# Two edge stages of a graph network: the order of the norm's work in the second, and the loop of the first written out

## The edit

The generator's order in the second edge stage is new: at the start of a step what is left of the statistics is finished, then the factors of the next group (N) and the row statistics of the group after it form one stream. The first seven gaps of a step stay empty (`QUIET`), and each later gap takes one piece. Before, the factors began at the second tile, and at the last tile half the statistics were issued in a run. On ScalarE the Relus stand ahead of the vector scalings. In the first edge stage the hardware loop becomes straight code.

```diff
-            if layer == 1:
-                for g in range(STEPS + DEPTH - 1):
-                    body(groups(g, 0), units_before(g), kinds_at(g), g < STEPS - 1, first(g + 1))
-                return
-            for g in range(LOOPED.start):
-                body(groups(g, 0), units_before(g), kinds_at(g), True, first(g + 1))
-            with run.Fori(0, len(LOOPED)) as i:
-                body(groups(i, LOOPED.start), i * U + units_before(LOOPED.start), KINDS, True, KINDS[0])
-            for g in range(LOOPED.stop, STEPS + DEPTH - 1):
-                body(groups(g, 0), units_before(g), kinds_at(g), False, first(g + 1))
+            for g in range(STEPS + DEPTH - 1):
+                body(groups(g, 0), units_before(g), kinds_at(g), g < STEPS - 1, first(g + 1))
...
                         if layer == 1 and "A" in kinds:
+                            if norm and (kind, j) in RELU_AT[kinds] and kinds == "BA":
+                                relu(at["N"], RELU_AT[kinds][kind, j])
                             for n in VECTORS_AT[kinds].get((kind, j), ()):
                                 vectors(at["A"], n)
-                            if norm and (kind, j) in RELU_AT[kinds]:
+                            if norm and (kind, j) in RELU_AT[kinds] and kinds == "A":
                                 relu(at["N"], RELU_AT[kinds][kind, j])
...
-                    pieces = row_stats(t, 1)
+                    pieces, QUIET = row_stats(t, 1), 7
 
                     def body(at, base, kinds, norm, ahead):
                         nonlocal pieces
+                        gaps = 0
+
+                        def more():
+                            nonlocal gaps
+                            gaps += 1
+                            if gaps > QUIET:
+                                next(pieces, None)
+
+                        straight(pieces)
+                        if norm:
+                            pieces = row_factors(t, at["N"])
+                            if at["N"] + 1 < STEPS:
+                                pieces = chain(pieces, row_stats(t, at["N"] + 1))
                         for j in range(EG):
-                            if norm and j == 1:
+                            if kinds == "A" and j == EG - 1:
                                 straight(pieces)
-                                pieces = row_factors(t, at["N"])
-                            if norm and j == EG - 1 and at["N"] + 1 < STEPS:
-                                if kinds == "A":
-                                    straight(pieces)
-                                rest = row_stats(t, at["N"] + 1)
-                                for k in range(K // 2):
-                                    next(rest)
-                                pieces = chain(pieces, rest)
-                            tile(t, at, j, kinds, lambda: next(pieces, None))
+                            tile(t, at, j, kinds, more)
                         if not norm:
                             straight(pieces)
```

## The computation

```python
h = jnp.maximum(_layernorm(x, axis=-1), 0.0)          # whole row, then Relu
x = x + _L1_gnn_ref(h, ...)
# inside, before the message:
s, v = _eq_ln(node_input, ln1_w0, ln1_b0, ln1_w1)      # scalars (64) and vectors (32 x 3) apart
ms = src_s[edge_src] + dst_s[edge_dst]
mv = src_v[edge_src] + dst_v[edge_dst]
```

## The kernel as it stood

| | before |
|---|---|
| time, median of three | 3371.01 us (3369.76 to 3374.76) |
| profiled execution, span in the trace | 3370.5 us, 3368.4 us |
| VectorE busy, share of the span | 2986.7 us, 89% |
| TensorE busy | 2468.4 us, 73% |
| ScalarE busy | 2202.5 us, 65% |
| 600 to 800 us (first edge stage): TensorE, VectorE busy, of 200 us; granted clock | 200.00 us, 195.40 us; 1.00 |
| 1800 to 2000 us (second edge stage): the same | 147.91 us, 188.87 us; 0.92 |

### Its profile

The page is one execution under the profiler, slowest core; times in us unless marked ns, Lnnn a source line. Parts: engine busy times, 40 slices in busy tenths (PEclk is TensorE's granted clock), DMA queues, the critical chain, the costliest instruction groups (busy, mean ns, idle before and its releaser), DMA issues. The chain is left out here.

```text
span 3368.4 us, 77921 instructions
## 1 busy us (share of the span) xinstructions
PE 2468.4 (73%) x16926; PEld 2167.2 (64%) x16926; DVE 2986.7 (89%) x15269; ACT 2202.5 (65%) x6676; POOL 1534.0 (46%) x1308
## 2 busy tenths in 40 slices
PE   1000699999999588874777777776476479999998
PEld 0000599999998577754666666665366457777776
DVE  7999799999999888867999999998888678888885
ACT  3888577777777344444666666665244378888885
POOL 1444555555553488874455544452377501111111
PEclk9999999999999799997999999998688889999999
DMA  4887433332331255541111111110255466666663
GB/s 175 323 320 299 140 94 94 94 95 86 95 94 60 38 70 68 69 59 50 48 51 51 51 49 48 50 51 26 100 165 162 123 182 148 160 146 160 146 144 52
DMA packets 156526, 373.64 MB, mean 111 GB/s; under 512 B 42298, under 2 KB 85338, under 8 KB 145552
## 3 DMA queue, kind: packets, MB, share of 16 engines
q1 hardware_dynamic: 66640, 249.49, 21.5%
q0 software_dynamic: 89664, 121.73, 19.6%
HBM read 210.91 MB, written 167.15 MB: 112 GB/s over the span
## 5 line engine op out<-in xcount | busy, mean ns | idle before, releaser
L939 PE MATMUL e_tp<-weights_all,e_normed 128*128 128x128 f32 x1176 | 202.6, 283 | 566.8 <-DMA e_normed<-table_g,dst 345.1
L939 PEld LDWEIGHTS e_tp<-weights_all,e_normed 128*128 128x128 f32 x1176 | 145.2, 150 | 607.6 <-issue 537.4
L992 ACT COPY e_turned<-e_tp 128x384 f32<-128x384 f32 x980 | 468.4, 478 | 75.9 <-PE e_tp L939 54.8
L1532 POOL DMA_INDIRECT out<-a_rows,row x196 | 310.5, 1584 | 131.9 <-ACT a_rows L1608 106.6
L1781 POOL DMA_DIRECT2D out<-f_o x98 | 83.5, 852 | 598.8 <-DVE f_o L1836 590.1
L912 POOL DMA_INDIRECT e_rows<-out,src x196 | 199.2, 1016 | 333.7 <-ACT weights_l L1031 149.1
L1608 ACT COPY a_rows<-a_out 128x160 f32<-128x160 f32 x394 | 115.7, 294 | 342.3 <-DMA out<-a_rows,row 185.9
L912 POOL DMA_INDIRECT e_normed<-table_g,src x196 | 201.7, 1029 | 245.9 <-PE e_tp L939 221.9
L1564 PE MATMUL a_out<-weights_l,a_turned 128*128 128x160 f32 x788 | 205.8, 345 | 133.5 <-ACT a_turned L1603 131.1
L1535 POOL DMA_INDIRECT table_agg<-a_rows,row x196 | 197.1, 1006 | 166.0 <-ACT a_rows L1608 119.6
L1564 PEld LDWEIGHTS a_out<-weights_l,a_turned 128*128 128x128 f32 x788 | 128.4, 204 | 191.1 <-ACT a_turned L1603 180.7
(11 more groups left out here) (319 smaller groups left out, 9901.7 us busy)
## 6 DMA issues: line engine op xcount, KB each, us to landing
n_x<-in_x SPq DMA_DIRECT2D x28, 1120.0 KB, 7.4
out<-n_x SPq DMA_DIRECT2D x28, 1120.0 KB, 4.1
table_g<-n_g SPq DMA_DIRECT2D x28, 1120.0 KB, 4.9
table_agg<-e_fill SPq DMA_DIRECT2D x49, 640.0 KB
q_x<-out SPq DMA_DIRECT2D x49, 640.0 KB
f_x<-out SPq DMA_DIRECT2D x49, 640.0 KB, 3.9
f_agg<-table_agg SPq DMA_DIRECT2D x49, 640.0 KB, 5.7
out<-f_o POOLq DMA_DIRECT2D x98, 320.0 KB
```

The costliest lines, as they stand in the source:

```text
L939: last = nc.tensor.transpose(tp[:, slot, c * P:(c + 1) * P], src[:, c * P:(c + 1) * P], w["ident"])
L992: nc.scalar.copy(turned[:, KINDS.index(kind), j % RING], tp[:, slot, 0:3 * P]).then_inc(tp_moved, 1)
L1532: dma = nc.gpsimd.indirect_dma_start(table, to, rows[:, i % EG], None, bounds_check=bound, oob_is_err=False, compute_op=ALU.add)
```

## Measured

The kernel now needs 1.1% less time.

The changed kernel takes 3333.62 us (median of four runs, 3331.10 to 3336.11), against 3370.53 us before: a ratio of 0.9886, 95% interval 0.9871 to 0.9901. The profiled executions differ by 39.4 us (spans of 3368.4 and 3329.0 us).

The account below looks back on a forecast made before the run. VectorE was taken to set the second edge stage's pace. From 3371 us, 30 us for that stage and 6 us for the first were subtracted, giving 3335; the forecast was 3336 us, range 3318 to 3358.

Parts of the forecast that it names:

- an earlier message for VectorE: Second edge stage: factors finished about a tile sooner, so VectorE's message wait, 25.9 us in the profiled window, mostly goes.
- late factors make a late message: Second edge stage: the message is late because the norm's factors are; ScalarE waits 64.3 us for them.
- ScalarE's and TensorE's waits should mostly go: Second edge stage: ScalarE's 64.3 us wait for factors and TensorE's 142.8 us for normed rows should mostly vanish.
- The gather stall: Second edge stage: VectorE waiting for gathered rows; 0.2 to 0.3 us of stall a step was kept.
- the strongest way to a slower kernel: Second edge stage: VectorE stalls on unfinished gather or Relus, 0.6 us a step beyond the gain, +29 us; slower overall 0.09.
- the forecast gain of 0.6 to 0.7 us a step: Second edge stage: VectorE's idle time falls by this much a step, over 48 steps about 30 us.
- No less work: Second edge stage: the change gives VectorE no less work; its own time is 15.3 us a step.
- what happens at the loop's end: First edge stage: writing the loop out saves 0.1 to 0.2 us in 47 iterations, about 6 us.
- The instruction fetch: First edge stage, loop written out: the added instruction fetch is small beside the data that move.

## Looking back

### Why the prediction was right, and where it was not

The prediction said 3336 us, 30 us from the second edge stage and 6 from the first. Measured were 3333.62 us; by the trace the second stage gave 34.2 us and the first 6.9.

**The main cause, an earlier message for VectorE, was named and holds.** VectorE sets the pace of the second stage, and its largest wait was the one for the message of a step's first tile. Over 1600 to 2200 us its waits for messages went from 27.0 to 10.2 us, and none of those left is at the first tile. Over the same stretch all of VectorE's listed idle time went from 37.0 us in 37.1 steps to 15.6 us in 38.9 steps, from 1.00 to 0.40 us a step; times 48 steps that is 29 of the 34 us.

**Why the message was late was only half seen.** The prediction took it that late factors make a late message, step by step. The link between is TensorE's clock. Before the change TensorE stood idle for some 3 us at the turn of each step, waiting for the rows that the factors scale. In 27 of the 37 steps from 1600 to 2200 us the granted clock was then 0.58 to 0.67 over the next 4.1 us; where it was 0.58, TensorE did 20 matmuls in place of 32. VectorE waited for the message in 25 of these 27 steps, and in none of the 10 whose clock stayed at 1.00, though the factors were as late there. The test was to change nothing but this: 20 idle transposes ahead of TensorE's wait in the old kernel brought the clock to 1.00, left the factors as late as before (ScalarE still waited 62.9 us for them), and took the second stage from 802.1 to 752.0 us and the kernel to 3324.5 us. The change shortens the pause at the step's turn to 1.0 to 1.2 us, and the clock behind it stayed at 1.00 in all 39 steps. It does not keep the clock up everywhere: at the third tile it fell in 18 of the 39, and the waits that are left stand behind these.

**Which of two moves makes the factors come in time was not told apart.** The prediction named both together: the factors begun in the first tile, and the statistics put behind them. With the start of the factors moved back to the second tile, and all else as in the change, ScalarE waited only 1.3 us for the factors (64.3 before) and the clock at the step's turn stayed at 1.00, so the rest of the change was enough for that. Even so 18.6 of the 34.2 us were lost: 24.9 us of message wait stood at the third tile, behind the low clock there, and why this wait is longer than in the change is not shown.

**"ScalarE's and TensorE's waits should mostly go" was too much for TensorE.** ScalarE's wait for the factors went, but TensorE's for the normed rows fell only from 142.8 to 104.6 us: it fell at the step's turn and rose from 1.01 to 1.65 us at the third tile. The Relus, now ahead of the vector scalings on ScalarE, are the reason for that rise: with the old order of the two put back the pause was 1.01 us again and the kernel took 3320.0 us, 13.6 us less, with a second stage of 758.4 us. TensorE's wait for transposed data that ScalarE copies rose too, from 13.6 to 46.3 us, and the Relus' old place did not lower it (51.0 us). The prediction did not price the Relus. VectorE's new stream by itself is thus worth about 44 us in that stage (802.1 to 758.4), of which the Relus' new place gave about 10 back.

**The gather stall was overpriced.** The prediction kept 0.2 to 0.3 us a step of waiting for gathered rows, and gave it as the strongest way to a slower kernel. It measured 3.0 us in 600, 0.08 us a step, half of what it was before (6.3 us). The loop of gather and statistics fits within the step. That the forecast gain of 0.6 to 0.7 us a step came so close to the measured 0.60 us of idle time is in part luck: what was left is mostly message wait, which the prediction expected to go, in place of gather stall, and the Relus' cost stood against a larger gain of the stream.

**"No less work" for VectorE is right for the operations, not for their time.** Busy time per step went from 15.18 us (563.07 / 37.1) to 15.03 us (584.51 / 38.9), worth some 7 us over 48 steps, which the prediction did not expect and no run took apart.

**The first stage: right size, the engine not named.** The prediction expected 6 us from what happens at the loop's end, "on TensorE's side" of VectorE's wait too. ScalarE's loop alone written out took the stage from 697.3 to 689.9 us, all of the gain. The Trainium skill, page "Advanced Engine Details and Errata", section "Control Flow Timing", gives about 108 ns for a compare-and-branch; the copy behind the loop's end was 0.20 us late here, and no run split that delay further. The instruction fetch is small, as the prediction took it: the two instruction queues moved 3.6 of 375 MB, against 2.4 of 374 before.

What stays open is whether the new order would gain anything at a clock of 1.00 throughout. With idle transposes added at the turn of the step the changed kernel did not get faster (3331.3 us): its clock was at 1.00 there already, and still fell at the third tile of 18 of 39 steps. Filling those pauses too was not tried. VectorE was busy 591.8 of 600 us in the old order at full clock, so little can be left there.

### What to carry to other kernels

When VectorE waits for a product at a step's turn, read TensorE's granted clock in the few microseconds behind its own pause before reordering anyone's work: if it falls there, a shorter pause or idle matmuls into a spare bank may bring as much as a new order. When a change has several parts on different engines, undo each by itself; here one part gave back a fifth of what another had gained. A hardware loop on an engine that feeds the bottleneck costs its loop end once an iteration, even where that engine itself has slack.

### What the runs showed of the hardware

After pauses of nearly the same length, 2.86 us each, TensorE kept its clock at 1.00 over the next 4.1 us in one step (from 1888.3 us) and fell to 0.58 in another (from 1920.0 us, the transposes at its start still at 0.52 us for three). Of 37 such pauses, 2.6 to 3.2 us long, 27 were followed by a clock of 0.58 to 0.67. In the changed kernel with added transposes, pauses of 1.56 and 1.65 us with 1.5 us of work between them were followed by the low clock as well, 0.60 over 4 us. And work that computes nothing, 20 transposes of 0.12 us at each step's turn, made the old kernel 48 us faster (3372.66 to 3324.49 us).
